# Score maxima of groups 1 to 3: spread by VectorE, transposed once per head, copied as four rows by ScalarE

## The edit

For groups 1, 2 and 3 VectorE writes each of a head's four maxima 32 times side by side, into a 128 x 128 view of the tile `xno`. One transpose then puts the four parts of the row on partitions 0, 32, 64 and 96 of a PSUM bank, 128 columns each, and ScalarE copies them with four instructions of 128 columns into the one row of `q_lm`. The new VectorE copy waits for its reduction and, from the third wide head on, for an earlier transpose that reads the same half of the tile. Group 0 stays as it was.

```diff
--- before.py
+++ after.py
@@ -43,6 +43,7 @@
 NG = len(GROUPS)
 POOL_GROUPS = NG - 1
 PE_MASKED = (0,)
+WIDE = (1, 2, 3)
 POOL_LOWS = (("Q", 1, 0), ("Q", 1, 1), ("K", 0, 2), ("K", 0, 3))
 
 
@@ -147,6 +148,11 @@
     return KINDS[e[0]].index(e) + 1
 
 
+def wide_count(e):
+
+    return [r for r in KINDS["R"] if r[1] in WIDE].index(e) + 1
+
+
 def low(e):
 
     return ({"Q": "I", "K": "J"}[e[0]], *e[1:])
@@ -258,6 +264,7 @@
         q_lm = sb("q_lm", [HD + 1, KV, COLS], f32r)
         part = sb("part", [P, NG, 2, 4, 4])
         gmx = sb("gmx", [P, NG, 2, 4])
+        wide = xno[:, :, :].rearrange("p e (n c) -> p e n c", n=4)
 
 
         lg, gexp, top = (sb(n, [P, NO, E]) for n in ("lg", "gexp", "top"))
@@ -285,7 +292,7 @@
         wq_in = [sem(f"wq_in{p}") for p in range(PAIRS)]
         wkvg_in, w1_in, w2_in, wo_in, masks_in = map(sem, ("wkvg_in", "w1_in", "w2_in", "wo_in", "masks_in"))
         kh1_in = [[sem(f"kh1_in{p}_{c}") for c in range(NC)] for p in range(PAIRS)]
-        q_twice = sem("q_twice")
+        q_twice, wide_ready = sem("q_twice"), sem("wide_ready")
         consts, ones_row = sem("consts"), sem("ones_row")
         pool_added, dve_added = sem("pool_added"), sem("dve_added")
         ln_step, xn_ready, pool_low, lg_ready, gate_step, comb_ready, y_added = map(
@@ -586,6 +593,13 @@
                     _, g, eo = e
                     p, ch = GROUPS[g]
                     act.wait_ge(row_done, nth(e))
+                    if g in WIDE:
+                        for n in range(4):
+                            at = W * ch + P * n
+                            last = nc.scalar.activation(q_lm[HD:HD + 1, 2 * p + eo, at:at + P],
+                                                        bank(e)[32 * n:32 * n + 1, 0:P], ACT.Copy, scale=-1.0)
+                        last.then_inc(row_ready, 1)
+                        continue
                     nc.scalar.activation(q_lm[HD:HD + 1, 2 * p + eo, W * ch:W * ch + W], bank(e)[HD:HD + 1], ACT.Copy,
                                          scale=-1.0).then_inc(row_ready, 1)
                 if e == ("T", 2):
@@ -813,7 +827,14 @@
                                                        op0=ALU.add, op1=ALU.max, accum_out=dst).then_inc(pre_used, 1)
                     if b % 4 == 3 and k == len(chunks) - 1:
                         dve.wait_ge(pre_used, n)
+                        r = ("R", g, eo)
                         nc.vector.reduce_max(gmx[:, g, eo, :], part[:, g, eo, :, :], AX.X).then_inc(max_ready, 1)
+                        if g in WIDE:
+                            dve.wait_ge(max_ready, nth(r))
+                            if nth(r) > 2:
+                                dve.wait_ge(row_done, nth(r) - 2)
+                            nc.vector.tensor_copy(wide[:, eo], gmx[:, g, eo, :, None].broadcast_to([P, 4, 32])
+                                                  ).then_inc(wide_ready, 1)
                 if kind == "T":
                     gate(e[1])
                 if kind == "Y":
@@ -976,6 +997,11 @@
                 if kind == "R":
 
                     _, g, eo = e
+                    if g in WIDE:
+                        pe.wait_ge(wide_ready, wide_count(e))
+                        nc.tensor.transpose(bank(e)[:, 0:P], wide[:, eo].rearrange("p n c -> p (n c)"),
+                                            ident[:, :]).then_inc(row_done, 1)
+                        continue
                     pe.wait_ge(max_ready, nth(e))
                     for n in range(4):
                         last = nc.tensor.transpose(bank(e)[0:HD + 1, P * n:P * n + P],
```

## What the kernel has to compute

```python
xn = layernorm(x)                                    # x: (1, 2048, 128)
q, k, v = xn @ Wq.T, xn @ Wk.T, xn @ Wv.T            # 16 query heads, 4 key/value heads of 64
scores = einsum('bhqd,bhkd->bhqk', q, k) * 64**-0.5 + causal
out = softmax(scores) @ v                            # softmax subtracts a maximum per query row
x = x + out @ Wo.T + moe(xn)                         # 8 experts, top 2, and a shared one
```

## Where the time went without the edit

| what | value |
|---|---|
| median of 3 runs | 147.8 us (147.7 to 147.84) |
| profiled execution: its time, and its span | 147.91 us, 145.6 us |
| PE busy, PEld busy | 139.0 us (95%), 95.6 us (66%) |
| DVE, ACT, POOL busy | 112.8 us (77%), 76.3 us (52%), 69.3 us (48%) |
| chain that ended last, by engine | PE 85%, DVE 9%, POOL 2% |
| granted TensorE clock | 0.999 to 1.0 on all cores |

### Profiler output for the unedited kernel

How to read it: one execution, slowest core, us unless ns; L and a number is a source line. 1 busy time by engine, 2 the same in 40 slices (tenths; PEclk the granted TensorE clock), 3 DMA queues, 4 the chain that set the end, 5 groups by cost and what they waited for, 6 DMA issues and landing times.

```text
span 145.6 us, 2368 instructions; the slowest of 8 cores (144.8 to 145.7 us)
## 1 busy us (share of the span) xinstructions
PE 139.0 (95%) x762; PEld 95.6 (66%) x762; DVE 112.8 (77%) x274; ACT 76.3 (52%) x114; POOL 69.3 (48%) x64
## 2 busy tenths in 40 slices
PE   4989999999999999999999999999999999999983
PEld 4965878768848467665578548487775575875342
DVE  1688899968997889998479778988372698999551
ACT  4118989998677702260578525646452157554030
POOL 3000007068979997207980089999669950000000
PEclk9999999999999999999999999999999999999999
DMA  4699702074003030000003000030000000000000
GB/s 108 170 292 360 211 24 53 0 179 111 0 4 72 0 72 0 7 0 2 0 0 72 4 0 0 0 72 0 0 4 0 0 0 4 0 18 0 2 0 18
DMA packets 3757, 6.78 MB, mean 47 GB/s; under 512 B 665, under 2 KB 1314, under 8 KB 3746
## 3 DMA queue, kind: packets, MB, share of 16 engines
q1 hardware_dynamic: 3746, 6.64, 16.7%
HBM read 3.85 MB, written 0.13 MB: 27 GB/s over the span
## 4 chain that ended last, share of the span: by engine, by line
PE 85%; DVE 9%; POOL 2%; issue 1%; ACT 0%; DVEq 0%; POOLq 0%
PE od L1037 20%; PE st L1024 10%; PE st L1025 10%; DVE part L807 6%; PE free L969 6%; PE free L901 5%; PE free L1046 3%; PE od L1061 3%; PE od L946 2%; PE od L969 2%; PE free L999 2%; DVE x_sb L811 2%; PE free L954 2%; PE free L981 2%; PE free L946 2%; POOL x_sb L433 2%
## 5 line engine op out<-in xcount | busy, mean ns | idle before, releaser
L509 POOL TENSOR_TENSOR acc<-acc,pT 128x1024 f32<-128x1024 f32 (+7 forms) x20 | 34.3, 1714 | 10.6 <-PE od L1037 7.8
L610 ACT ACTIVATE pT<-st 128x1024 f32<-128x1024 f32 (+1 forms) x23 | 22.2, 970 | 26.7 <-PE st L1025 24.9
L1024 PE MATMUL st<-q_hh,k_hl 128*128 128x512 f32 (+4 forms) x96 | 33.2, 351 | 0.0
L1025 PE MATMUL st<-q_lm,k_h 65*128 65x512 f32 (+4 forms) x96 | 30.4, 342 | 0.0
L807 DVE TENSOR_REDUCE part<-free 128x1 f32<-128x512 f32 (+1 forms) x33 | 21.3, 675 | 1.5 <-PE free L969 1.4
L1024 PEld LDWEIGHTS st<-q_hh,k_hl 128*128 128x128 f32 x96 | 18.2, 190 | 5.2 <-issue 2.7
L1037 PE MATMUL od<-pT,v_sb 128*64 128x512 f32 (+7 forms) x128 | 21.4, 460 | 0.0
L969 PE MATMUL free<-k_hl,q_hh 128*128 128x512 f32 (+1 forms) x52 | 20.9, 434 | 0.3 <-ACT v_sb L582 0.2
L1025 PEld LDWEIGHTS st<-q_lm,k_h 65*128 65x128 f32 x96 | 18.2, 189 | 2.4 <-issue 0.2
L860 DVE TENSOR_TENSOR acc<-acc,pT 128x1024 f32<-128x1024 f32 (+6 forms) x11 | 11.2, 1017 | 4.4 <-PE od L1037 3.9
L1037 PEld LDWEIGHTS od<-pT,v_sb 128*64 128x64 f32 x128 | 8.0, 136 | 9.3 <-issue 7.6
(11 more groups left out here) (187 smaller groups left out, 250.7 us busy)
## 6 DMA issues: line engine op xcount, KB each, us to landing
k_h<-k_hl SPq DMA_DIRECT2D x16, 128.0 KB, 2.3
x_sb<-in_x SPq DMA_DIRECT2D x4, 256.0 KB, 8.0
w_sb<-in_w1b SPq DMA_DIRECT2D x1, 580.5 KB, 8.6
w_sb<-in_w SPq DMA_DIRECT2D x1, 576.0 KB
wq_sb<-in_wq SPq DMA_DIRECT2D x2, 256.0 KB, 7.0
wo_sb<-in_wo SPq DMA_DIRECT2D x1, 512.0 KB, 10.1
q_hh<-q_hh SPq DMA_DIRECT2D x2, 256.0 KB, 3.5
wkvg_sb<-in_wkvg SPq DMA_DIRECT2D x1, 264.0 KB, 5.9
```

The source lines that it names most:

```text
L509: pool.tensor_tensor(total, total, probs(u)[:, :, at:at + w], ALU.add).then_inc(pool_added, 1)
L610: nc.scalar.activation(probs(u)[:, :, lo:], st[u % 2][:, :, lo:], ACT.Exp, scale=SCALE).then_inc(exp_ready, 1)
L1024: mm(dst, k_hl[:, kv, keys], q_hh[:, kv, cols], start=True, stop=False)
L1025: last = mm(dst, k_h1[:, kv, keys], q_lm[:, kv, cols], start=False, stop=True)
```

## On the chip

New time over old: 1.0189, so slower.

The changed kernel took 150.52 us (median of 4 runs, 150.46 to 150.58) against 147.75 us for the kernel before (4 runs, 147.32 to 147.84): 1.0189 times as long, 95% interval 1.0172 to 1.0207. It is 2.77 us slower, outside the forecast range.

What follows compares the result with a forecast made beforehand. TensorE was taken to set the time where the change acts. Group terms of +0.15, -0.35 and +0.1 us summed to -0.1 us, giving 147.7 us, no measurable change, range 147.0 to 148.5 us.

Steps and rivals of the forecast that it cites:

- The saving on TensorE: Groups 1 to 3: six wide transposes in place of 24 remove 18 at 0.109 us, 1.96 us, if nothing else binds.
- VectorE's copy: Per wide head: the added copy waits for its own maximum, some 0.35 us, from a 0.17 us reduction and 0.28 us operation.
- ScalarE's short copies: Row copies: 128 columns cost about 0.25 us, four about 1.0 us, 0.45 us more per head.
- Group 1: TensorE saves 0.65 us but waits for row copies ending near 47.0 us, not 46.17; about +0.15 us net.
- group 2: 0.65 us saved, about 0.3 lost waiting for the second head's wider chain and a delayed mask: -0.35 us.
- Group 3: Second transpose waits for VectorE, and ScalarE's copies hold back the next group's scores: +0.1 us.
- strongest way to the other side: Copies nearer 0.28 us, buffers freed late: group 1 loses 0.55 us, group 3 0.3 us; 148.3 us. Slower overall: chance 0.32.

## Review

### Why the prediction was wrong

The prediction said no measurable change, 147.7 us; the change cost 2.77 us. The main cause is two delays in the path from the maxima to the rows, the 512 maxima per head that the second pass subtracts: VectorE's new copy is held while GpSimd adds, and ScalarE's four copies, each from another partition, run one after the other without overlap. With the spread done by a reduction in place of the copy the changed kernel took 149.5 us; with one row copy per head in place of four (which leaves three of the four parts of the row out), 149.04 us; with both edits 147.75 us, the time of the kernel before.

**The saving on TensorE was rightly expected to vanish, but not where it did.** The forecast priced 18 transposes at 0.109 us, 1.96 us in all, and gave all but 0.1 us of it back to waits. A result like that came out only with both delays gone: 147.71 us (ratio 0.9996, 0.9972 to 1.002) with the reduction and all row copies from one partition (three of the four parts of a row left out again). That this is the forecast's 147.7 us is partly luck: up to the first sum of denominators this kernel is 0.29 us ahead of the kernel before, and it loses 0.37 us at the end, which was in no term. There TensorE waits 0.8 us for the spreads of groups 2 and 3, 0.47 us at group 1 for ScalarE to empty a bank, and 0.39 us at the end for VectorE's sums. An engine that was busy behind its transposes now waits there: a chain that runs through an engine says that its work ended last, not by how little the next one was earlier.

**VectorE's copy was priced by a row that GpSimd did not disturb.** This step failed first. The forecast took 0.28 us from a 128-column operation near group 3, and 0.35 us per head with its waits. The six copies took 0.23 us three times, and 0.54, 1.24 and 1.92 us where a GpSimd add had started before them, ending 0.08 to 0.09 us after it. TensorE waited 1.32 us at group 1 and 1.24 us at group 2. A TENSOR_REDUCE that moves the same elements at the same place took 0.29 us beside a GpSimd add of 2.08 us. The Trainium skill, page "SBUF — State Buffer", section "Who interferes with whom", says that VectorE copies in a fast two-port mode contend with GpSimd for a shared pair of ports, which the one that issues first keeps for its whole instruction, that operations with two inputs in SBUF contend with GpSimd's reads, and that on trn2 a tensor_reduce never contends; the traces agree, with 1.92 us held against 0.29 us not held. The kernel before showed it too, in rows of its timeline that the forecast did not use, a mask operation with both inputs in SBUF:

```profile
69.07 1.81 POOL L509 TENSOR_TENSOR acc<-acc,pT 128x768 f32<-128x768 f32 x1 [0.17 <-POOL acc L509]
...
69.73 1.30 DVE L847 TENSOR_TENSOR w_sb<-w_sb,all_masks 128x128 f32<-128x128 f32 x1
```

It ended at 71.03, just behind the add's end at 70.88; near group 3 the same operation on the same size took 0.28 us with GpSimd idle. The reduction of the maxima, 0.17 us at every place, was never held.

**ScalarE's short copies: the size was close, the reason and the weight were not.** The forecast extrapolated 0.25 us for 128 columns, 1.0 us for four; a straight line through its two rows, 0.53 us for 512 columns and 0.36 us for 256, gives 0.275 and 1.1 us. Measured: 1.11 us for four, 2.25 us for eight at group 1, so the rows were ready at 47.54 us where 47.0 was forecast. But the cost does not come from cutting a row into four. Four copies from one partition took 0.73 to 0.75 us, and in the kernel before they cost nothing (147.85 us, ratio 0.9999). The copies of the change start on partitions 0, 32, 64 and 96 in turn, and then each begins only when the one ahead has ended: 0.28 us apart in place of 0.16. Put into the kernel before, copies from changing partitions alone cost 1.4% (149.97 us, ratio 1.0093 to 1.0187). With the spread as a reduction, the choice of partition alone was worth 149.5 - 147.71 = 1.8 us.

**By place.** Group 1 was forecast at +0.15 us, group 2 at -0.35 us, together -0.2 us; measured were +1.54 us, from the first product with v to the first sum of denominators. At group 1 the two delays stand side by side: the first matmul behind the rows starts at 47.50 us with the reduction, at 47.53 us with one row copy, at 47.59 us with neither, and at 46.69 us when both delays are gone. This is why removing one alone gains little there. At group 2 it is the held copy, which made TensorE wait 1.24 us where 0.3 us was forecast: with the reduction 0.28 us of this wait is left. Group 3 was forecast at +0.1 us and lost 0.44 us to the row copies: the stretch from the first to the second expert product, in which TensorE waits for its rows, took 3.22 us, and with one copy per head the 2.78 us of before. The forecast's strongest way to the other side, short copies of 0.28 us with buffers freed late, did come true as far as the copies go, but it stopped at 148.3 us: it had no held copy in it, and no loss at the end (without the held copy the kernel still took 149.5 us, and lost 0.82 us there).

**The end was not foreseen.** Another 0.75 us is lost between the second expert product and the last denominator, where nothing was changed. About half of it stands only in the two kernels that have both the wide form and late rows in group 3, the changed one and the one with the reduction. VectorE's first two sums of the last group took 4.20 us where they took 3.50; the last of GpSimd's adds now ran beside them from start to end:

```profile
116.54 4.20 DVE L881 TENSOR_TENSOR acc<-acc,pT 128x1024 f32<-128x1024 f32 x2 [2.54 <-PE od L1063]
...
117.61 2.05 POOL L516 TENSOR_TENSOR acc<-acc,pT 128x512 f32<-128x512 f32 x1 [0.17 <-POOL acc L516]
...
133.09 1.23 DVE L881 TENSOR_TENSOR acc<-acc,pT 128x1024 f32<-128x1024 f32 x1 [0.47 <-DVE acc L881]
```

Being late as a whole does not do it: with one row copy per head the kernel was 1.25 us late before group 3 but lost nothing at group 3's rows, and the two sums took 3.49 us. How much late rows cost here is not settled either: with row copies from changing partitions in the kernel before, the two sums took 3.87 us and the end lost only 0.06 us.

The other half, 0.36 to 0.38 us, stands in every kernel with the wide form, even in those as fast as the kernel before, and in none with the old transposes. There VectorE sits idle for 0.46 to 0.47 us ahead of one sum (the last row above), 0.10 us in the kernel before, with nothing in the profile that releases it late. It is the same sum on all eight cores of all five kernels with the wide form, early or late, so it comes with the wide form whatever the timing. What causes it was not tried and stays open.

### What to carry to other kernels

Before a VectorE operation is put on a critical path, look at what GpSimd does at that moment, and price the operation by a row at the same place and with the same kind of operands; a reduction over an axis of length one spread the same elements without being held. ScalarE's short copies that followed one another overlapped here when they read from one partition and ran end to end when the partition changed, so a layout that saves matmuls by putting parts of a row on four partitions has to pay for collecting them. Work taken from the busiest engine is worth only the slack of what ends next: here, with both delays gone, the 12 transposes saved up to the first sum of denominators, 1.31 us by the forecast's price, left 0.29 us there, and a stall at the end took that away.

### What was not expected of the hardware

Eight ScalarE copies of 1 x 128 took 1.36 to 1.40 us when all read partition 0, or all partition 64, and 2.22 to 2.25 us when the partition changed from one to the next among 0, 32, 64 and 96; they all wrote to partition 64, so the change on the reading side was enough. A VectorE COPY of 128 x 128 in float32 between SBUF tiles took 0.23 us beside an idle GpSimd and up to 1.92 us beside a GpSimd add that had started 0.25 us before it.
